# A second-layer half placed inside the last gram's code and reached by jumps; the second table in two parts; steps moved behind the product transposes

## The diff under test

It does four things. The step ("second", 2, 1) is not laid at its place in TensorE's code: a block `aside` with it is laid between the second and the third quarter of the last gram, a jump at its old place goes there, a jump at its end goes back to the start of the gram, and a jump behind the gram's second quarter passes over it. TensorE's code is aligned to 256 instructions ahead of ("first", 2). The second table (n = 1) comes, and is split, in two halves like the first, with its one-hot rows made between them and the ScalarE step `ids_cast` later. In the batches 0 to 2, `turn` steps stand behind `zt` (batch 0, 1) or ahead of it (1, 2), and ("last", 1) behind ("zt", 2).

```diff
--- before.py
+++ after.py
@@ -38,6 +38,7 @@
 Q = 32
 NQ = P // Q
 BANK = 512
+FETCH = 256
 F16_EXACT = 2048.0
 ONE_HOT = (26, 25, 23, 20, 18, 17, 16, 15, 7, 5, 6, 19)
 LATE = 2
@@ -172,7 +173,7 @@
         w_in = sem("w_in")
 
 
-        pieces = [[(0, vq[n] // 2), (vq[n] // 2, vq[n])] if n == 0 else [(0, vq[n])] for n in range(NO)]
+        pieces = [[(0, vq[n] // 2), (vq[n] // 2, vq[n])] if n < 2 else [(0, vq[n])] for n in range(NO)]
         groups = [[(q, q + IW) for q in range(0, vq[n], IW)] for n in range(NO)]
         groups[0][0:1] = [(q, q + 1) for q in range(IW)]
         pair0 = [sum(vq[:n]) // IW for n in range(NO)]
@@ -243,7 +244,8 @@
                 steps.append(("turn", sum(s[0] == "turn" for s in steps)))
         half = VQ // 2
         steps += [("ids", 0), ("ids", 1), ("ids_turn",), ("rows", 0), ("hot", 0, 0, 2), ("parts", 0, 0), ("hot", 0, 2, half),
-                  ("parts", 0, 1), ("hot", 0, half, VQ), ("ids_cast",), ("rows", 1), ("parts", 1, 0), ("hot", 1, 0, VQ)]
+                  ("parts", 0, 1), ("hot", 0, half, VQ), ("rows", 1), ("hot", 1, 0, 2),
+                  ("parts", 1, 0), ("ids_cast",), ("hot", 1, 2, half), ("parts", 1, 1), ("hot", 1, half, VQ)]
         for n in range(NO - LATE):
             if n + 2 < NO:
                 steps.append(("parts", n + 2, 0))
@@ -261,21 +263,21 @@
         turns(1)
         steps += [("look", n1, 0, 2), ("gram", 0, 2), ("look", n1, 2, 4), ("gram", 0, 3), ("products", 0, 0), ("compact", 0, 0),
                   ("look", n1, 4, vq[n1])]
-        turns(1)
-        steps += [("zt", 0, 0), ("first", 0, units[0:2], all_tiles), ("gram", 1, 0), ("first", 0, units[2:3], all_tiles)]
+        steps += [("zt", 0, 0)]
+        turns(1)
+        steps += [("first", 0, units[0:2], all_tiles), ("gram", 1, 0), ("first", 0, units[2:3], all_tiles)]
         turns(1)
         steps += [("gram", 1, 1), ("first", 0, units[3:4], all_tiles), ("gram", 1, 2), ("second", 0, 0), ("gram", 1, 3),
-                  ("products", 1, 0), ("compact", 1, 0)]
-        turns(1)
-        steps += [("second", 0, 1), ("zt", 1, 0), ("first", 1, units[0:2], all_tiles)]
-        turns(1)
-        steps += [("last", 0), ("gram", 2, 0), ("first", 1, units[2:3], all_tiles), ("gram", 2, 1),
-                  ("first", 1, units[3:4], all_tiles)]
-        turns(1)
-        steps += [("gram", 2, 2), ("second", 1, 0), ("gram", 2, 3), ("products", 2, 0), ("compact", 2, 0),
-                  ("second", 1, 1), ("last", 1), ("zt", 2, 0)]
-        turns(1)
-        steps += [("first", 2, units, all_tiles)]
+                  ("products", 1, 0), ("compact", 1, 0), ("second", 0, 1)]
+        turns(1)
+        steps += [("zt", 1, 0)]
+        turns(1)
+        steps += [("first", 1, units[0:2], all_tiles), ("last", 0), ("gram", 2, 0), ("first", 1, units[2:3], all_tiles),
+                  ("gram", 2, 1), ("first", 1, units[3:4], all_tiles)]
+        turns(1)
+        steps += [("gram", 2, 2), ("second", 1, 0), ("gram", 2, 3), ("products", 2, 0), ("compact", 2, 0), ("second", 1, 1)]
+        turns(1)
+        steps += [("zt", 2, 0), ("last", 1), ("first", 2, units, all_tiles)]
         turns(1)
         steps += [("second", 2, 0)]
         turns(1)
@@ -520,9 +522,22 @@
             keep_warm(WARM[0])
             take = {"ids": broadcast_ids, "ids_turn": turn_ids, "look": look_up, "turn": turn_rows, "gram": gram, "zt": turn_products,
                     "first": first_layer, "second": second_layer, "last": last_layer}
+            main = nc.bb_map["main"]
             for what, *which in steps:
+                if (what, *which) == ("first", 2, units, all_tiles):
+                    pe.addr_align(FETCH, max_nops=0)
+                if (what, *which) == ("second", 2, 1):
+                    pe.br("aside")
+                    nc.switch_bb("gram_begin", parent=main)
+                    continue
                 if what in take:
                     take[what](*which)
+                if (what, *which) == ("gram", 3, 1):
+                    pe.br("gram_end")
+                    nc.switch_bb("aside", parent=main)
+                    second_layer(2, 1)
+                    pe.br("gram_begin")
+                    nc.switch_bb("gram_end", parent=main)
 
         @block.vector
         def _(dve):
```

## The program it belongs to

```python
e = jnp.stack([tbl_0[ids[:, 0]], ..., tbl_26[ids[:, 26]]], axis=1)   # 512 x 27 x 128, f32
dot = jnp.einsum('bnd,bmd->bnm', e, e)
z = dot.reshape(512, 27 * 27)[:, pairs with i < j]                   # 351 products a row
h = jnp.concatenate([z, dense_ctx], axis=1)                          # 512 x 367
h = jnp.maximum(h @ W_top1 + b_top1, 0.0)                            # 512 x 512
h = jnp.maximum(h @ W_top2 + b_top2, 0.0)                            # 512 x 256
y = h @ W_top3                                                       # 512 x 1
```

## Baseline

| | before |
|---|---|
| time, median of 3 runs (lowest, highest) | 113.59 us (113.02, 113.86) |
| the profiled execution: its own time / its span | 112.78 / 110.9 us |
| TensorE matmul busy | 98.7 us (89% of the span) |
| VectorE / ScalarE / GpSimd busy | 63.0 / 59.6 / 64.9 us |
| granted TensorE clock, mean of the span | 0.969 |
| shares of the chain that ended last | TensorE 77%, VectorE 6%, issue 5%, ScalarE 4%, DMA 4% |

### One profiled run, no edit

How to read it: one execution, slowest core, us unless ns; L and a number is a source line. 1 busy time by engine, 2 the same in 40 slices (tenths; PEclk the granted TensorE clock), 3 DMA queues, 4 the chain that set the end, 5 groups by cost and what they waited for, 6 DMA issues and landing times.

```text
span 110.9 us, 3567 instructions
## 1 busy us (share of the span) xinstructions
PE 98.7 (89%) x1522; PEld 82.4 (74%) x1522; DVE 63.0 (57%) x131; ACT 59.6 (54%) x116; POOL 64.9 (59%) x67
## 2 busy tenths in 40 slices
PE   6799799999999999999999899979996994518992
PEld 5676588788688688689879788777883993517990
DVE  3598999999998998998906211622015320054000
ACT  4465899969869959969322721342514351010232
POOL 5677777777777778778677776777776000000000
PEclk9999999999999999999999999999999999995589
DMA  3999999989977999321122111122121000000000
GB/s 62 227 275 230 228 210 255 256 212 231 256 208 170 249 234 173 90 63 47 53 53 67 52 53 53 47 67 58 53 53 47 24 0 6 6 0 6 0 0 1
DMA packets 7451, 12.13 MB, mean 109 GB/s; under 512 B 3811, under 2 KB 4451, under 8 KB 7436
## 3 DMA queue, kind: packets, MB, share of 16 engines
q1 hardware_dynamic: 5308, 7.77, 28.7%
q0 software_dynamic: 1984, 4.07, 14.3%
q10 hardware_dynamic: 144, 0.07, 0.3%
HBM read 11.90 MB, written 0.00 MB: 107 GB/s over the span
## 4 chain that ended last, share of the span: by engine, by line
PE 77%; DVE 6%; issue 5%; ACT 4%; DMA 4%; SPq 2%
PE ps_acc L427 37%; PE ps_gram L462 11%; PE ps_acc L490 9%; PE ps_emb L443 6%; PE ps_acc L504 5%; DMA table<-in_tbl 4%; DVE z L572 3%; PE ps_emb L490 2%; PE ps_gram L490 2%; PE ps_acc L515 2%; DVE zc L370 2%; ACT hi L608 1%; PE ps_z L476 1%; SPq L328 1%; PE ps_z L409 1%
## 5 line engine op out<-in xcount | busy, mean ns | idle before, releaser
L356 POOL DMA_INDIRECT emb<-in_tbl,ids_sb x62 | 63.3, 1022 | 19.9 <-issue 18.6
L427 PE MATMUL ps_acc<-hot,hi 125*128 125x512 f32 (+1 forms) x100 | 39.6, 396 | 0.7 <-DVE hot L557 0.6
L427 PE MATMUL ps_acc<-hot,lo 125*128 125x512 f32 (+1 forms) x100 | 38.1, 381 | 0.0
L557 DVE TENSOR_SCALAR hot<-id_row,cst 125x1024 fp32r<-125x1024 f32 (+1 forms) x41 | 28.3, 748 | 2.1 <-ACT id_row L622 2.0
L427 PEld LDWEIGHTS ps_acc<-hot,hi 125*128 125x128 f32 x100 | 19.0, 190 | 4.7 <-DVE lo L534 1.2
L427 PEld LDWEIGHTS ps_acc<-hot,lo 125*128 125x128 f32 x100 | 19.0, 190 | 2.9
L608 ACT ACTIVATE emb_t<-ps_acc 128x512 f32<-128x512 f32 (+1 forms) x12 | 14.2, 1186 | 6.5 <-PE ps_acc L427 6.4
L572 DVE STREAM_TRANSPOSE z<-ps_gram 128x832 f32<-128x832 f32 (+2 forms) x5 | 4.4, 875 | 21.0 <-PE ps_gram L462 21.0
L608 ACT ACTIVATE hi<-table 125x1024 fp32r<-125x1024 f32 (+2 forms) x13 | 13.8, 1058 | 3.5 <-DMA table<-in_tbl 3.5
L534 DVE TENSOR_TENSOR lo<-table,hi 125x1024 fp32r<-125x1024 f32 (+2 forms) x13 | 15.2, 1170 | 0.6 <-ACT hi L608 0.6
L462 PE MATMUL ps_gram<-emb_t 128*27 128x27 f32 x1024 | 12.9, 192 | 2.1 <-issue 2.1
(11 more groups left out here) (46 smaller groups left out, 67.3 us busy)
## 6 DMA issues: line engine op xcount, KB each, us to landing
table<-in_tbl SPq DMA_DIRECT2D x9, 448.0 KB
table<-in_tbl SPq DMA_DIRECT2D x2, 560.0 KB
emb<-in_tbl,ids_sb POOLq DMA_INDIRECT x62, 4.9
w<-in_W_top SPq DMA_DIRECT2D x4, 128.0 KB
table<-in_tbl SPq DMA_DIRECT2D x9, 52.0 KB
table<-in_tbl SPq DMA_DIRECT2D x2, 224.0 KB
table<-in_tbl SPq DMA_DIRECT2D x2, 65.0 KB
cst<-in_consts ACTq DMA_DIRECT2D x1, 68.0 KB, 2.1
```

Source lines behind the costliest of these rows:

```text
L356: pool.indirect_dma_start(emb[:, t % ES, s, :], None, tables[f], bass.IndirectOffsetOnAxis(ap=index, axis=0)).then_inc(rows_in[t], 16)
L427: last = pe.matmul(ps_acc[:, n % 2, b0:B], part[0:VP, n % PR, q, :], hot[0:VP, slot(n, q), q % IW, b0:B], start=(q == 0 and part is hi), s ...
L557: dve.tensor_scalar(hot[0:VP, slot(n, q0), k0:k1, b0:B], id_row[0:VP, n % IR, k0:k1, b0:B], row, None, ALU.is_equal).then_inc(hot_ready, 1)
```

## Timing with the edit

The kernel now needs 7.2% less time.

| | before | after |
|---|---|---|
| time, median (lowest, highest), 4 runs each | 113.31 us (111.93, 113.86) | 104.72 us (104.37, 105.18) |
| ratio, 95% interval | | 0.928 (0.918 to 0.938) |
| profiled execution: its time / its span | 112.78 / 110.9 us | 104.67 / 102.8 us |
| mean granted TensorE clock of the span | 0.969 | 1.000 |
| matmul busy, share of the span | 98.7 us, 89% | 95.9 us, 93% |

The change makes the kernel about 7% faster.

The account below looks back on a forecast made before the run. The prediction held that at the end TensorE waits for its own code, after which its clock falls. It summed 113.6 - 3.2 (stops) - 2.2 (clock) - 1.4 (waits) = 106.8 us, range 105.0 to 111.0.

Parts of the forecast that it names:

- The stops come from code that arrives late: Last gram: TensorE stands 1.77 and 1.91 us because code comes in blocks of about 256 instructions, some 3.3 us apart.
- The stops, 3.2 us: Last gram: both waits for code, 3.7 us, go, less 0.5 for jumps and a rest of waiting: 3.2 us.
- The clock, 2.2 us: Last first layer, behind the gram: 24 matmuls run at full clock instead of 1.2 GHz, saving 2.2 us.
- Shorter waits, 1.4 us: Earlier batches: moved turns fill 0.4 us (zt) and 0.6 (h), the second table in parts saves 0.4; together 1.4 us.
- The way to slower: Last gram: early entry throws out the block jumped back to; gram ends 2 us later, about 115.5 us; chance of slower 0.15.

## Afterwards

### Why the prediction was right

**Main cause.** The kernel became faster because TensorE no longer waits for its code inside the last gram. The two stops, 1.77 and 1.91 us, went to 0.10 us, and with them gone its clock stayed at 2.4 GHz (1.00 granted) through the last layers in all four runs, where it had fallen to 1.2 GHz (0.50). That is 3.8 us and 2.7 us of the 8.1 us of span; shorter waits ahead of the gram gave the other 1.6 us. It takes the alignment and the jumps together: without the jumps the kernel took 108.4 us, without the alignment 110.8, without both 111.5, with both 104.7. Put alone into the kernel before, the two brought it to 108.2 us.

**The stops come from code that arrives late: right, and shown.** The forecast read the two stops, about 256 instructions apart, as code that comes in blocks of that size. One 16 KB instruction packet moved ahead of each stop: in eight stops of five kernels TensorE went on 2.2 to 2.75 us after it began to move, while 256 instructions of the gram run in about 1.25 us. In the kernel before the packets began at 92.36 and 95.67 us, and TensorE went on at 94.58 and 98.04. With the half of layer 2 that the change sets aside in the next block, the packet of the block behind it moves as soon as that half starts: 0.16 us after its first matmul began, instead of 2.68 us after it without the jumps. The block is needed at about 92.2 us by estimate, so it was asked for 3.2 us ahead; the forecast said some 3. With the half laid a quarter of the gram earlier, by count inside the block that TensorE was in already, the packet was late and the stop was back (1.59 us, 108.9 us). That tells early entry from alignment and jumped code as such.

**The stops, 3.2 us: too low.** Both stops, 3.7 us, were taken off, less 0.5 us for the jumps and a rest of waiting. The jumps cost 0.10 us in all and no rest of waiting was left; 3.8 us measured.

**The clock, 2.2 us: right in direction, 2.7 measured, but the reason was too simple.** The last 24 first-layer products were to run at full clock in place of half. The prediction said that without the stops TensorE idles about as long as between the other batches, where the clock held. A hold of 1.93 us put in by a semaphore, with the code on time, brought the fall back in all four runs (108.9 us), so idle time is enough for it and late code is not needed. But no stops is not enough to prevent it: with alignment and jumps alone on the kernel before, the clock fell in three of four runs (108.2 to 108.7 us against 106.8). With only the steps of batch 2 put back the kernel took 106.3 us, and in its profiled run the last first layer took 1.6 us longer, mostly at half clock; yet one of its four runs had a mean clock of 1.000 and took as long. In all four runs of the whole change the clock held. Whether the moved steps of batch 2 hold it is not shown; four runs each do not rule out that part of it was luck, and what in the idle pattern decides it was not settled.

**Shorter waits, 1.4 us: 1.6 measured.** The second table in two parts and the moved steps were to shorten the waits ahead of the last gram. That gram began at 89.88 us instead of 91.48. The second table in two parts took away the 0.6 us wait for the one-hot rows, of which 0.25 us was left at the end of the look-ups; the rest comes from steps put into waits. The 0.97 us of waiting for h went, but 0.40 us of waiting for the sorted products came in its place, so 0.57 us of the forecast 0.6 is left. Some 0.5 us lies in the third gram's last quarter, which began 1.27 us ahead of the transposition of its products before and 0.72 now; why stays open, so this part of the term came out by luck. The embedding rows from GpSimd came early enough, as assumed (their last packet ends at 86.5 us in both kernels).

**The way to slower (the jump back finds its block thrown out, 115.5 us): did not happen.** Between 85 and 92 us of the changed kernel one code packet moved, that of the block ahead; the gram followed the set-aside half without a gap. A jump back is not free everywhere, though: without the alignment TensorE stood 1.71 us between the half and the gram. The Trainium skill (Runtime: NRT & Kernel Launch, Instruction fetch mechanics) says that a jump to a target outside a window of two pages must fetch that page first. The trace agrees so far that a jump into the next block and back to the one before cost no further packet (one between 85 and 92 us); a farther jump was not tried. The same section of the Trainium skill calls the crossing of a 16 KiB border mostly hidden; in this gram the two crossings cost 1.77 and 1.91 us, and the measurement decides.

**The sum.** 3.2 + 2.2 + 1.4 = 6.8 us was forecast, 8.1 us of span came (8.6 us between the medians); all three terms were sized a little low, by 0.6, 0.5 and 0.2 us. So the measured 104.72 us lies 0.3 us below the low end of the stated range, 105.0 to 111.0; the sum started from 113.6 us, and the measured ratio of 0.928 makes 105.4 us of that.

### What to carry to other kernels

A run of very short matmuls can outrun its own code: look for idle time put down to "issue" that comes about 256 instructions apart, and compare it with the instruction packets in the DMA view. Code that is due anyway and slow to run can be laid inside the next block and jumped to early, so that the block behind it is on its way before the fast code begins; where the block borders lie decides whether it works, so align first (here alignment was worth 3.1 us without jumps, and 6.1 us with them). A stop just ahead of heavy TensorE work costs more than its length if the clock falls behind it: a hold of 1.93 us made the kernel 4.2 us slower. Whether small waits elsewhere decide over the fall is not settled here.

### What the runs showed of the hardware that was not expected

- Where a jump enters a block, the packet of the block behind it moves at once, even where TensorE then goes back for some 250 instructions: packet at 88.98 us, 0.16 us after the jumped code began; the block first needed at about 92.2 us by estimate; no stop.
- The code packet itself took 0.9 to 1.3 us ahead of the stops, but TensorE went on only 2.2 to 2.75 us after it began to move.
- The clock's fall differs from run to run of one kernel: with alignment and jumps alone on the kernel before, one run of four kept 1.000 and took 106.8 us, three fell and took 108.2 to 108.7.
